# A Flamingo-style block on one core: TensorE turns the first layernorm and GpSimd makes the low parts of the first batch's probabilities

### What is the reference?

```python
def block(x, ctx, mask, g_xattn, g_ffn, Wq, bq, Wk, bk, Wv, bv, Wo, bo, w_gate, w_up, w_down):
    n = layernorm(x)                                   # no gain or bias
    q, k, v = heads(n @ Wq + bq), heads(ctx @ Wk + bk), heads(ctx @ Wv + bv)
    scores = where(mask == 0, -1e9, q @ k.T / sqrt(32))
    x = x + tanh(g_xattn) * (unheads(softmax(scores) @ v) @ Wo + bo)
    n = layernorm(x)
    h = silu(n @ (w_gate / 127).T) * (n @ (w_up / 127).T)
    return x + tanh(g_ffn) * (h @ (w_down / 127).T)
```

### What does the change do?

TensorE turns the first layernorm by matmuls against the identity, and ScalarE and VectorE split it out of PSUM, in place of a split followed by four transposing DMAs. The keys of the first batch are computed apart and written straight into their blocks from PSUM, in place of a DMA; key and value biases come in as one more matmul row, so that PSUM is split without a float32 copy between. The loads of the gate and up weights and of Wo are issued at the start, on SyncE's queue. The third and fourth low query parts, the scan of Wv, the value scale and the scan of the first quarter of the gate weights move into the steps of the first batch, where the places of the other scans and splits are shifted too. In the first batch GpSimd multiplies the inverse sums by 2^14 before it normalises, and makes the low parts of the probabilities; `low_parts(WU)` moves from step 8 to 11. The low parts of the values go from GpSimd to VectorE. The unshown rest of the diff names semaphores and tiles and passes the key bias as a row.

```diff
-V_STEP = [0, 1, 3, 4, 6, 8, 9, 11]
-LARGEST_STEPS = {0: [(WG, 1)], 1: [(WG, 2), (WG, 3)], 4: [(WU, 0)], 5: [(WU, 1), (WU, 2)], 6: [(WU, 3)],
-                 8: [(WO, 0)], 9: [(WD, 0)], 11: [(WD, 1)], 13: [(WD, 2)], 14: [(WD, 3)]}
-ACROSS_STEPS = {2: WG, 7: WU, 9: WO, 15: WD}
-SPLIT_STEPS = {0: [(WG, 1)], 3: [(WG, 2)], 4: [(WG, 3)], 6: [(WU, 0), (WU, 1)], 7: [(WU, 2)], 8: [(WU, 3)],
-               10: [(WO, 0)], 12: [(WD, 0)], 13: [(WD, 1)]}
-CLEAR_STEPS = {2: [(1, 0)], 3: [(1, 1)], 17: [(2, 0)], 18: [(2, 1)]}
-LOW_STEPS = {4: WG, 13: WO}
+V_STEP = [1, 3, 4, 6, 7, 8, 9, 11]
+KEY_STEPS = {0: (0, 1, 2), 2: (3, 4, 5), 4: (6, 7)}
+LARGEST_STEPS = {2: [(WG, 0)], 4: [(WG, 1), (WG, 2)], 5: [(WG, 3)], 7: [(WU, 0)], 8: [(WU, 1), (WU, 2)],
+                 9: [(WU, 3)], 10: [(WO, 0)], 13: [(WD, 0), (WD, 1)], 14: [(WD, 2), (WD, 3)]}
+ACROSS_STEPS = {1: WV, 6: WG, 10: WU, 11: WO, 15: WD}
+SPLIT_STEPS = {0: [(WG, 0)], 1: [(WG, 1)], 3: [(WG, 2)], 5: [(WG, 3)], 8: [(WU, 0), (WU, 1)], 9: [(WU, 2)],
+               10: [(WU, 3)], 12: [(WO, 0)], 13: [(WD, 0)], 15: [(WD, 1)]}
+CLEAR_STEPS = {6: [(1, 0)], 7: [(1, 1)], 17: [(2, 0)], 18: [(2, 1)]}
+LOW_STEPS = {6: WG, 11: WU, 15: WO}
...
             load_x(0)
             sp.dma_start(wk_sb, wk.rearrange("(k p) n -> p k n", p=P)).then_inc(wk_loaded, 16)
-            for half in (0, 1):
-                cols = slice(HALF * CT * half, HALF * CT * (half + 1))
-                sp.dma_start(ctx_sb[:, :, cols], ctx_t[:, :, cols]).then_inc(ctx_loaded[half], 16)
-                if half == 0:
-                    sp.dma_start(pt_sb[:, :, :], wq.rearrange("(k p) n -> p k n", p=P)).then_inc(wq_loaded, 16)
-                    for dst, src in ((bq_sb, bq), (bk_sb, bk)):
-                        sp.dma_start(dst[:, :], src).then_inc(bias_loaded, 16)
+            sp.dma_start(ctx_sb[:, :, 0:CT], ctx_t[:, :, 0:CT]).then_inc(ctx_loaded[0], 16)
+            sp.dma_start(bk_line[:, :], bk_row).then_inc(row_loaded, 16)
+            sp.dma_start(pt_sb[:, :, :], wq.rearrange("(k p) n -> p k n", p=P)).then_inc(wq_loaded, 16)
+            for dst, src in ((bq_sb, bq), (bk_sb, bk)):
+                sp.dma_start(dst[:, :], src).then_inc(bias_loaded, 16)
+            sp.dma_start(ctx_sb[:, :, CT:B * CT], ctx_t[:, :, CT:B * CT]).then_inc(ctx_loaded[1], 16)
             load_mask(0)
             sp.dma_start(bv_sb[:, :], bv.partition_broadcast(P)).then_inc(small_loaded, 16)
             sp.dma_start(gates[:, 0:1], g_xattn.partition_broadcast(P)).then_inc(small_loaded, 16)
             sp.dma_start(gates[:, 1:2], g_ffn.partition_broadcast(P)).then_inc(small_loaded, 16)
-            turn_layernorm(0, 0)
             sp.dma_start(wv_sb, wv.rearrange("(k p) n -> p k n", p=P)).then_inc(wv_loaded, 16)
-            sp.wait_ge(const_set, 3)
-            sp.wait_ge(k_lo_done, 1)
-            for j in range(HPC):
-                part = slice(HD * j, HD * (j + 1))
-                sp.dma_start(k_rows[part, :, CT * j:CT * (j + 1)], k_parts[part, :, 0:CT]).then_inc(k_first, 16)
-            sp.wait_ge(k_first, 16 * HPC)
+            sp.dma_start(stage_a[:, :].rearrange("p (k n) -> p k n", k=KD),
+                         wg_t.rearrange("(k p) n -> p k n", p=P)).then_inc(wg_loaded, 16)
+            sp.dma_start(stage_b[:, :].rearrange("p (k n) -> p k n", k=KD),
+                         wu_t.rearrange("(k p) n -> p k n", p=P)).then_inc(wu_loaded, 16)
+            sp.dma_start(x1[:, :, :], wo.rearrange("(k p) n -> p k n", p=P)).then_inc(wo_loaded, 16)
             load_x(1)
...
-            def low_values(b):
-                pool.wait_ge(v_hi_done, b + 1)
-                pool.tensor_tensor(v_lo[0:CT, b % 2, :], v32[0:CT, b % 2, :], v_hi[0:CT, b % 2, :],
-                                   ALU.subtract).then_inc(v_lo_done, 1)
+            def normalise_scaled(c, t):
+
+                pool.wait_ge(rsum_done, TT * c + t + 1)
+                inverse = rsums[:, c % 2, t, :]
+                pool.tensor_scalar(inverse, inverse, P_TOP, None, ALU.mult).then_inc(rsum_scaled, 1)
+                pool.wait_ge(rsum_scaled, TT * c + t + 1)
+                p3 = prob[:, c % 2, t, :].rearrange("p (h s) -> p h s", h=HPC)
+                pool.tensor_tensor(p3, p3, inverse.unsqueeze(2).to_broadcast((P, HPC, CT)),
+                                   ALU.mult).then_inc(prob_done, 1)
+
+            def low_probs(c, t):
+                pool.wait_ge(p_hi_done, TT * c + t + 1)
+                pool.tensor_tensor(p16[:, t, :, CT:2 * CT],
+                                   prob[:, c % 2, t, :].rearrange("p (h s) -> p h s", h=HPC),
+                                   p16[:, t, :, 0:CT], ALU.subtract).then_inc(p_lo_done, 1)
...
                 for n in range(ALL_STEPS):
                     if 1 <= n <= FIRST_STEPS:
-                        normalise(0, (n - 1) // TT, (n - 1) % TT)
-                    if n - 2 in V_STEP:
-                        low_values(V_STEP.index(n - 2))
+                        normalise_scaled((n - 1) // TT, (n - 1) % TT)
+                    if 3 <= n < FIRST_STEPS + 3:
+                        low_probs((n - 3) // TT, (n - 3) % TT)
...
+            def high_turned(k):
+
+                act.wait_ge(xt_done, k + 1)
+                act.activation(xt_hi[0][:, k, :], big[k][:, :], ACT.Identity, scale=XN_SCALE).then_inc(xn_hi_done[0], 1)
...
                 act.activation(high, p3.unsqueeze(2).to_broadcast((P, HPC, 2, CT)), ACT.Identity,
-                               scale=P_TOP).then_inc(p_hi_done, 1)
+                               scale=1.0 if isinstance(b, int) and b == 0 else P_TOP).then_inc(p_hi_done, 1)
...
+            def first_keys():
+
+                act.wait_ge(k0_done, 1)
+                act.wait_ge(const_set, 4)
+                act.wait_ge(scale_done, SCALE_ORDER.index(KB) + 1)
+                for j in range(HPC):
+                    part = slice(HD * j, HD * (j + 1))
+                    act.activation(k_blocks[part, 0, :, CT * j:CT * (j + 1)], k0_bank[part], ACT.Identity,
+                                   scale=wscale[part, KB:KB + 1]).then_inc(k0_hi_done, 1)
...
-            high_layernorm(0, 0)
-            act.wait_ge(bias_loaded, 32)
-            copy_keys(0, 0)
-            copy_keys(1, 0)
+            for k in range(KD):
+                high_turned(k)
             split_weights(WQ, wq_hi[:, :, :], pt_sb[:, :, :])
-            copy_keys(2, 0)
-            copy_keys(3, 0)
-
-            act.dma_start(stage_a[:, :].rearrange("p (k n) -> p k n", k=KD),
-                          wg_t.rearrange("(k p) n -> p k n", p=P)).then_inc(wg_loaded, 16)
-            copy_q(0, 0)
-            high_keys(0)
-            copy_q(0, 1)
-            copy_q(0, 2)
-            copy_q(0, 3)
             act.wait_ge(small_loaded, 48)
             act.activation(tgate[:, :], gates[:, :], ACT.Tanh).then_inc(tgate_done, 1)
-            act.wait_ge(k_first, 16 * HPC)
-            act.dma_start(stage_b[:, :].rearrange("p (k n) -> p k n", k=KD),
-                          wu_t.rearrange("(k p) n -> p k n", p=P)).then_inc(wu_loaded, 16)
-            split_in_parts(WG, 0)
-            copy_keys(0, 1)
+            copy_q(0, 0)
+            copy_q(0, 1)
+            first_keys()
+            copy_q(0, 2)
             first_batch()
             front(1, 0)
             with act.Fori(1, B - 1) as b:
...
-            def low_keys(half):
-                cols = slice(HALF * CT * half, HALF * CT * (half + 1))
-                dve.wait_ge(k_hi_done, half + 1)
-                dve.scalar_tensor_tensor(k_lo[:, :, cols], k_stage[half], wscale[:, KB:KB + 1],
-                                         k_hi[:, :, cols], ALU.mult, ALU.subtract).then_inc(k_lo_done, 1)
+            def first_keys():
+                for j in range(HPC):
+                    part, cols = slice(HD * j, HD * (j + 1)), slice(CT * j, CT * (j + 1))
+                    dve.wait_ge(k0_hi_done, j + 1)
+                    dve.scalar_tensor_tensor(k_blocks[part, 1, :, cols], k0_bank[part], wscale[part, KB:KB + 1],
+                                             k_blocks[part, 0, :, cols], ALU.mult,
+                                             ALU.subtract).then_inc(k0_lo_done, 1)
+
+            def low_keys(n):
+                cols = KEY_COLS[n // KD]
+                dve.wait_ge(k_hi_done, n + 1)
+                dve.scalar_tensor_tensor(k_lo[:, n % KD, cols], k_bank[n][:, 0:cols.stop - cols.start],
+                                         wscale[:, KB:KB + 1], k_hi[:, n % KD, cols], ALU.mult,
+                                         ALU.subtract).then_inc(k_lo_done, 1)
+
+            def low_turned(k):
+                dve.wait_ge(xn_hi_done[0], k + 1)
+                dve.scalar_tensor_tensor(xt_lo[0][:, k, :], big[k][:, :], XN_SCALE, xt_hi[0][:, k, :], ALU.mult,
+                                         ALU.subtract).then_inc(xn_lo_done[0], 1)
             def low_queries(b, c):
...
+            def low_values(b):
+                dve.wait_ge(v_hi_done, b + 1)
```

(215 more changed lines are left out.)

80 lines of the change are left out of this document (29 added, 51 removed).

### What did one profiled run look like?

One profiled execution on the slowest core, in us unless ns is written; L12 is line 12 of the kernel. 1 busy time (PEld: TensorE's weight loads), 2 busy tenths in 40 slices (PEclk: granted clock), 3 DMA queues, 4 the chain that ended last, 5 costly groups with the idle time before them and its releaser, 6 DMA issues.

```text
span 854.5 us, 14444 instructions
## 1 busy us (share of the span) xinstructions
PE 787.3 (92%) x4252; PEld 350.8 (41%) x4252; DVE 592.1 (69%) x1175; ACT 505.0 (59%) x1543; POOL 330.3 (39%) x363
## 2 busy tenths in 40 slices
PE   4495647999999999999999999999999999999998
PEld 3152212444444444444444444444444444434443
DVE  6588776587576767775867777777768587845441
ACT  2168773798159933894289716992499428941330
POOL 4006356244424443353424532543244343552230
PEclk9698857999999999999999999999999999999999
DMA  6757857434842466236535474347524662543001
GB/s 226 245 205 223 211 107 142 110 75 90 185 122 49 89 146 134 81 75 128 136 96 98 86 174 109 61 92 168 146 49 78 145 132 80 96 100 74 13 0 50
DMA packets 236950, 98.89 MB, mean 116 GB/s; under 512 B 213896, under 2 KB 219640, under 8 KB 236792
## 3 DMA queue, kind: packets, MB, share of 16 engines
q1 hardware_dynamic: 232440, 84.68, 43.9%
q10 hardware_dynamic: 4480, 13.85, 4.6%
HBM read 36.46 MB, written 11.54 MB: 56 GB/s over the span
## 4 chain that ended last, share of the span: by engine, by line
PE 47%; ACT 16%; DVE 6%; issue 4%; DMA 3%; ACTq 0%; POOL 0%; DVEq 0%; SPq 0%; POOLq 0%
PE big L1352 27%; PE big L1560 19%; ACT prob L710 9%; ACT stage_b L743 3%; DMA stage_b<-p 3%; DVE stage_b L1119 2%; DVE stage_b L1128 2%; ACT p L720 2%; PE aux L1460 1%; ACT stage_a L750 1%; DVE prob L1085 1%; DVE nmax L1092 1%; DVE p L1101 1%; ACT qa_hi L702 1%; PE sc L1442 0%
## 5 line engine op out<-in xcount | busy, mean ns | idle before, releaser
L594 POOL TENSOR_TENSOR stage_a<-stage_b,stage_a 128x512 f16<-128x512 f32 x96 | 111.2, 1158 | 289.0 <-ACT stage_a L750 289.0
L710 ACT ACTIVATE prob<-prob,nmax 128x77 f32<-128x77 f32 x512 | 176.2, 349 | 11.2 <-DVE nmax L1092 9.2
L1352 PE MATMUL big<-xt,wg_hi 128*128 128x512 f16 x768 | 182.0, 380 | 0.0
L1352 PE MATMUL big<-xt,wu_hi 128*128 128x512 f16 x768 | 181.6, 379 | 0.0
L1560 PE MATMUL big<-wd_hi,stage_a 128*128 128x512 f16 x768 | 169.8, 379 | 0.3 <-POOL stage_a L594 0.3
L1119 DVE SCALAR_TENSOR_TENSOR stage_b<-stage_b,big 128x512 f32<-128x512 f32 x96 | 65.7, 684 | 94.1 <-ACT stage_b L743 91.5
L582 POOL TENSOR_TENSOR prob<-prob,rsums 128x308 f32<-128x308 f32 x128 | 95.1, 760 | 81.7 <-DVE rsums L1097 81.7
L1352 PEld LDWEIGHTS big<-xt,wu_hi 128*128 128x128 f16 x768 | 74.0, 98 | 93.3 <-issue 6.0
L1560 PEld LDWEIGHTS big<-wd_hi,stage_a 128*128 128x128 f16 x768 | 73.7, 98 | 94.1 <-issue 5.5
L1352 PEld LDWEIGHTS big<-xt,wg_hi 128*128 128x128 f16 x768 | 70.5, 98 | 84.7
L692 ACT ACTIVATE xn<-xa 128x512 f16<-128x512 f32 x60 | 35.1, 623 | 115.5 <-DVE xa L1040 98.5
(11 more groups left out here) (141 smaller groups left out, 966.1 us busy)
## 6 DMA issues: line engine op xcount, KB each, us to landing
xa<-in_x SPq DMA_DIRECT2D x9, 1024.0 KB, 5.0
out<-x SPq DMA_DIRECT2D x28, 256.0 KB, 2.2
stage_a<-in_wg_t ACTq DMA_DIRECT2D x1, 3072.0 KB, 10.8
stage_b<-in_wu_t ACTq DMA_DIRECT2D x1, 3072.0 KB, 13.0
stage_a<-in_wd_t ACTq DMA_DIRECT2D x1, 3072.0 KB, 14.4
x<-in_x SPq DMA_DIRECT2D x12, 256.0 KB, 2.7
x<-in_x ACTq DMA_DIRECT2D x12, 256.0 KB, 2.7
wd_lo<-in_ctx_t SPq DMA_DIRECT2D x2, 616.0 KB, 9.1
```

The costliest lines, as they stand in the source:

```text
L594: pool.tensor_tensor(h_lo[:, m, :], hf[:, m % 2, :], h_hi[:, m, :], ALU.subtract).then_inc(h_lo_done, 1)
L710: ins = act.activation(cols, cols, ACT.Exp, bias=nmax[:, c % 2, t, j:j + 1], accum_out=psums[:, c % 2, t, j:j + 1])
L1352: mm = pe.matmul(bank, lhs, rhs, start=(n == 0), stop=(n == len(pairs) - 1))
```

### How fast was the old version?

| | before |
|---|---|
| median of 3 runs | 855.2 us (854.38 to 855.93) |
| profiled execution, time / span | 856.33 us / 854.5 us |
| mean granted TensorE clock | 0.967 of full |
| TensorE busy | 787.3 us (92%) |
| VectorE / ScalarE / GpSimd busy | 592.1 (69%) / 505.0 (59%) / 330.3 us (39%) |
| TensorE busy in 40 slices of 21.4 us, in tenths | 4495647999999999999999999999999999999998 |
| VectorE, same slices | 6588776587576767775867777777768587845441 |
| granted TensorE clock, same slices | 9698857999999999999999999999999999999999 |
| DMA busy, same slices | 6757857434842466236535474347524662543001 |

### Did it help?

The edit cost 2.2% of the run time.

| | before | after |
|---|---|---|
| median | 854.8 us | 873.1 us (872.23 to 874.07, 4 runs) |
| ratio to before | | 1.0216 (95% interval 1.0195 to 1.0237) |
| span of the profiled execution | 854.5 us | 870.4 us |

What follows compares the result with a forecast made beforehand. TensorE is full from about 140 us, so only how early the first batch gets it there counts; before, chains of waits bind. Head -15.5, tail +3.5, earlier loads -1 sum to -13 us: 842 us, range 834 to 850.

Steps and rivals of the forecast that it cites:

- the head: Ahead of the first batch's steps: first query matmul at about 25 us, first masking about 38.5; gains some 15.5 us.
- earlier loads: In the steps: earlier loads of three weights take transfers out, where ScalarE had waited; perhaps 1 us back.
- the tail: End of the steps: the last low part stands behind a 2.66 us clearing; together some 3.5 us lost.
- The steps stay about as long: First batch's steps: VectorE loses 16 low parts, 8.9 us, and takes over about as much work from the head.
- no engine is full before: Before about 140 us: the head is a chain of waits, the steps interleave VectorE, ScalarE and transposing DMAs.
- GpSimd's low parts: First batch's steps: GpSimd has room, but each costs about 0.79 us against 0.56 and lengthens each tile's chain.
- strongest counter-case: All 16 steps: the longer ScalarE-GpSimd hand-over sets the pace, 1 us more each, giving 857 us; chance of slower 0.07.

### Why was the prediction wrong: TensorE was left out of the steps?

The prediction was 842 us, a gain of 13 us: 15.5 from the head (all that lies ahead of the first batch's steps), 1 from earlier loads, less 3.5 at the tail (the end of these steps). Measured were 873.1 us against 854.8.

**The main cause.** Of the eight large key products the steps held two before (4.3 us of TensorE) and hold all eight after (21.3 us), and every float32 key and value product has a bias row more. Between 45 and 83 us TensorE is then busy 37.5 of 38 us (30.0 before), and the exps, whose maxima are long ready, stand in ScalarE's list behind the splitting of these products. With the key products cut to one of four chunks and the value bias rows left out, the kernel took 854.7 us, ratio 1.0003 to the kernel before: that removes the whole slowdown, and the key products left in the steps are then about 4 us, as much as there was before. The key products account for 11.7 us of it (that cut alone: 861.4 us), the value bias rows for 7.1 us (alone: 866.0 us). Of the 31 us between forecast and measurement, the two together are 18.4; the rest is lead that the head didn't gain and lead that was lost on the way, told below.

**"The steps stay about as long", since VectorE loses 16 low parts and takes over about as much: this is the step that failed.** Only VectorE's list was added up; the key products moved into the steps and the bias rows got no term. VectorE's sum did fall (592.1 to 586.2 us over the kernel), and it was worth nothing, as TensorE had become the full engine: in that window VectorE was busy 31.6 of 38 us before and 20.3 after, since it mostly waited. The prediction said that no engine is full before. But the page before has TensorE at 9 tenths already in its third slice (43 to 64 us), and between 45 and 83 us only 8.0 us were free, while the key products in that window grew from 8.6 to 21.3 us.

**Where a wait stands counts beside the work.** With the same products, but ScalarE and VectorE splitting the keys one step later, the kernel took 865.7 us, 7.4 us less than the kernel after. ScalarE had been told to split three key products in the step in which TensorE computes them, ahead of the next tile's exps. So part of what the two cuts remove can also be had with no product left out; how these gains overlap, no run shows.

**The head.** Forecast were the first query product at about 25 us and the first masking at 38.5; measured 29.51 and 43.30. The direction was right, and the term mis-sized: the masking came 4.8 us later than forecast, and the gain was 10.9 us instead of 15.5. The miss lies ahead of the queries, since from them to the masking 13.8 us passed, and 13.5 were forecast. TensorE's list opens with the keys of the first batch, 20 float32 products of only 77 columns, which take 9.70 to 19.89 us; the tiles of the layernorm were ready at 13.26 us and their turning stood behind them; that this order is what cost the time is read from the trace, and no run changed it. A gain that I had not foreseen is in there too: VectorE's four normalisations took 1.91 us in place of 6.14 (see the last section).

**GpSimd's low parts.** Their cost was forecast at 0.79 us each and measured at 0.75, against 0.56 on VectorE before. The Trainium skill, GPSIMD Engine Reference, section 8, says that for elementwise work VectorE is "structurally ~2× faster"; the two traces have 0.75 to 0.56 over 128x308, so they agree in direction and show a smaller factor. That the longer chain of each tile over GpSimd sets the pace of the steps was the prediction's strongest counter-case, at 857 us (its own 1 us on each of 16 steps, added to 842, makes 858). It had the direction of the outcome and the wrong mechanism: with the low parts back on VectorE and the head kept, the kernel took 874.3 us, as much as with them on GpSimd.

**The tail.** A loss of 3.5 us was forecast, from the low part of the last tile behind GpSimd's clearing. There is such a loss: from the exps of tile 15 to the first half of the last attention 13.1 us pass, against 7.7 before. But it is the same 13.1 us with the low parts on VectorE, where no low part stands behind the clearing, so the reason given was wrong. The traces show where the time passes: the last inverse sum on VectorE comes 6.7 us after these exps have started, against 1.8 before, which is 4.9 of the 5.4 us. Ahead of it in VectorE's list stand two scans of the down weights (3.37 us) and the low part of Wo (2.32 us); the change had put more scans there and the low part of Wo two steps later. That moving them back would save the time is not shown: with the scans spread over four steps and the low part of Wo two steps earlier, the last inverse sum came after 4.9 us, but the kernel took 876.2 us, no less than the 873.1 us without that edit. So what causes the tail's loss stays open. The same holds for the rest of the head's gain: even with both cuts the kernel is only level with before, having lost 5.8 of its 10.4 us of lead by tile 13 and 3.8 more by the first half.

**The earlier loads.** 1 us was forecast. In the kernel after no high part of a probability waits for a turned tile any more (2.94 us before), and the last half waits 5.30 us instead of 6.39; whether the loads did this and what it was worth, no run isolates.

### What carries over to other kernels?

Before work is moved into a stage that looks half empty, add up the list of every engine that gets some, TensorE too, and ask what stands behind it in the same list; free time in a slice is room only for work that fits into it and that nothing urgent has to wait behind. A consumer that splits or copies a product belongs a step behind it, not in the same step ahead of the work that sets the pace. Folding a bias into a product as a one-row matmul is not free: in float32 it cost here as much as any other contraction chunk.

### What did the runs show of the hardware?

**A one-row product costs almost as much as a 128-row one.** Over 512 columns in float32, at the full clock, the four chunks of a value product took 3.6 us (66.75 to 70.34), 0.9 each, and its bias row 1.0 us (to 71.35). Over all eight products a record of the bias row took 618 ns and one of a full chunk 671 (a float32 matmul shows as two records). The Trainium skill, TensorE: Matmul & The Clock Gate, section "Why this matters for your kernels", says that a single matmul with K=32 takes the "same time as K=128"; this trace agrees in that a single row is no cheaper either.

**Fewer than 231 columns were no cheaper.** Four chunks of a float32 key product took 1.99 us at 77 columns and 1.83 us at 231, both at full clock. The 32 weight loads of the 77-column chunks have a mean of 327 ns and cover 7.1 us of the 7.9 us that these chunks take; that the loads are the bound there is argued, and no run shows it.

**GpSimd and VectorE were slow beside each other.** Each case is read from two places that differ in what the other engine does; no run isolates it. Before, VectorE's four normalisations ran while GpSimd cleared a tile; after, the clearing is later. First the rows of before, VectorE and then GpSimd, then the row of after:

```profile
11.28 6.14 DVE L1035 TENSOR_SCALAR xa<-xa,mv,rstd 128x512 f32<-128x512 f32 x4
```
```profile
10.53 5.25 POOL L610 MEMSET wg_lo<- 128x3072 f16 x2
```
```profile
11.35 1.91 DVE L1050 TENSOR_SCALAR xa<-xa,mv,rstd 128x512 f32<-128x512 f32 x4
```

The other way round, GpSimd's scaling of four inverse sums, 0.22 us elsewhere, took 2.23 us beside VectorE's low part of Wo (137.87 to 140.19 us), in the kernel after:

```profile
138.03 2.23 POOL L587 TENSOR_SCALAR rsums<-rsums 128x4 f32<-128x4 f32 x1 [0.31 <-DVE rsums L1115]
...
142.58 0.22 POOL L587 TENSOR_SCALAR rsums<-rsums 128x4 f32<-128x4 f32 x1 [0.83 <-DVE rsums L1115]
```
